# Attention's q, k and v products from split to unsplit float32, and each score tile as two 64-row matmuls over halves of the keys

**Trace summary.** One profiled execution on the slowest core, in us unless ns is written; L12 is line 12 of the kernel. 1 busy time (PEld: TensorE's weight loads), 2 busy tenths in 40 slices (PEclk: granted clock), 3 DMA queues, 4 the chain that ended last, 5 costly groups with the idle time before them and its releaser, 6 DMA issues. The chain is left out here.

```text
span 1832.5 us, 33654 instructions
## 1 busy us (share of the span) xinstructions
PE 1546.3 (84%) x9069; PEld 1063.1 (58%) x9071; DVE 1184.9 (65%) x2633; ACT 898.2 (49%) x2080; POOL 741.8 (40%) x1008
## 2 busy tenths in 40 slices
PE   2799999999999999999999999999945399989800
PEld 1566666665666666566666666666623387766600
DVE  5666666667666666766667666666666665666853
ACT  2665666565666656566666656666634131111100
POOL 0433433333343443334344333433300377727475
PEclk6899999999999999999999999999977699999955
DMA  3600000000000000000000000000022114646432
GB/s 100 276 1 1 0 0 0 1 2 3 1 0 0 0 1 1 3 1 0 0 0 1 2 1 1 0 0 0 1 68 71 34 58 127 184 133 174 139 80 58
DMA packets 86665, 69.64 MB, mean 38 GB/s; under 512 B 7552, under 2 KB 78752, under 8 KB 86560
## 3 DMA queue, kind: packets, MB, share of 16 engines
q1 hardware_dynamic: 78080, 50.64, 8.9%
q0 software_dynamic: 8192, 16.79, 3.3%
q10 hardware_dynamic: 288, 0.92, 0.1%
HBM read 32.67 MB, written 35.65 MB: 37 GB/s over the span
## 5 line engine op out<-in xcount | busy, mean ns | idle before, releaser
L387 POOL TENSOR_SCALAR probs<-probs,row_inv 128x512 f32<-128x512 f32 (+7 forms) x512 | 391.1, 764 | 765.3 <-DVE row_inv L725 753.7
L647 ACT ACTIVATE probs<-ps_s,neg_max 128x512 f32<-128x512 f32 (+7 forms) x512 | 381.4, 745 | 322.9 <-DVE neg_max L737 317.7
L737 DVE TENSOR_REDUCE neg_max<-ps_s 128x1 f32<-128x512 f32 (+7 forms) x512 | 386.5, 755 | 184.0 <-PE ps_s L445 175.9
L457 PE MATMUL ps_pt<-ident,probs 128*128 128x128 f32 x2304 | 343.1, 276 | 6.0 <-ACT pt L588 5.6
L442 PE MATMUL ps_s<-k_st,q_hi 128*128 128x512 f32 (+2 forms) x768 | 312.8, 407 | 26.9 <-ACT probs L647 14.2
L457 PEld LDWEIGHTS ps_pt<-ident,probs 128*128 128x128 f32 x2304 | 268.9, 141 | 91.0 <-issue 36.2
L445 PE MATMUL ps_s<-k_st,q_lo 128*128 128x512 f32 (+2 forms) x768 | 309.1, 403 | 0.0
L474 PE MATMUL ps_o<-pt,v_two 128*64 128x512 f32 (+3 forms) x1536 | 289.9, 498 | 0.0
L588 DVE COPY pt<-ps_pt 128x128 f32<-128x128 f32 (+3 forms) x384 | 185.1, 482 | 84.7 <-PE ps_pt L457 78.9
L588 ACT COPY pt<-ps_pt 128x512 f32<-128x512 f32 (+3 forms) x384 | 203.5, 530 | 44.1 <-PE ps_pt L457 44.1
L442 PEld LDWEIGHTS ps_s<-k_st,q_hi 128*128 128x128 f32 x768 | 145.2, 189 | 124.2 <-issue 63.5
(11 more groups left out here) (214 smaller groups left out, 2253.2 us busy)
## 6 DMA issues: line engine op xcount, KB each, us to landing
sorted_h<-zeros SPq DMA_DIRECT2D x24, 512.0 KB, 5.5
rows<-sorted_h SPq DMA_DIRECT2D x48, 256.0 KB, 3.3
sorted_y<-y_rows SPq DMA_DIRECT2D x48, 256.0 KB, 2.2
xs<-in_L_attn_x_BSE SPq DMA_DIRECT2D x4, 512.0 KB, 7.1
raw<-in_L_ffn_gate_w SPq DMA_DIRECT2D x8, 256.0 KB, 3.1
raw<-in_L_ffn_up_w SPq DMA_DIRECT2D x8, 256.0 KB, 3.7
raw<-in_L_ffn_down_w SPq DMA_DIRECT2D x8, 256.0 KB, 4.3
sorted_h<-h,slot POOLq DMA_INDIRECT x128, 2.2
```

What stands on the lines that cost most here:

```text
L387: nc.gpsimd.tensor_scalar(pr, pr, row_inv[:, k:k + 1], 1.0, ALU.mult, ALU.mult).then_inc(norm_done, 1)
L457: last = tr(ps_pt[e][:, k, :], probs[:, u % (LAG + 1), (k0 + k) * P:(k0 + k + 1) * P], ident[:])
L647: nc.scalar.activation(probs[:, k, 0:n], ps_s[:, i % 2, 0:n], ACT.Exp, bias=neg_max[:, k:k + 1], accum_out=row_sum[:, k:k + 1]).then_inc(e ...
L737: nc.vector.tensor_reduce(neg_max[:, k:k + 1], ps_s[:, i % 2, 0:n], AX.X, ALU.max, negate=True).then_inc(max_done, 1)
```

**Timings so far.**

| what | value |
|---|---|
| measured, median of 3 | 1837.18 us |
| the profiled execution, its span | 1832.5 us |
| mean granted TensorE clock | 0.933 |
| busy: TensorE, weight loads, DVE, ACT, POOL | 1546.3, 1063.1, 1184.9, 898.2, 741.8 us |
| TensorE records (matmul) | 9069 |

**Reference program.**

```python
def _L0_attn_ref(x_BSE, w_q, w_k, w_v, w_o):
    q_BSHK = jnp.einsum('BSE,EHK->BSHK', x_BSE, w_q)
    k_BMHK = jnp.einsum('BSE,EHK->BSHK', x_BSE, w_k)
    v_BMHK = jnp.einsum('BSE,EHK->BSHK', x_BSE, w_v)
    Kq = q_BSHK.shape[-1]
    logits_BSHM = jnp.einsum('BSHK,BMHK->BSHM', q_BSHK, k_BMHK) / math.sqrt(Kq)
    ...
    mask = jnp.where(qpos >= mpos, 0.0, -jnp.inf)[None, :, None, :]
    probs_BSHM = jax.nn.softmax(logits_BSHM + mask, axis=3)
    out_BSHK = jnp.einsum('BSHM,BMHK->BSHK', probs_BSHM, v_BMHK)
    return jnp.einsum('BSHK,EHK->BSE', out_BSHK, w_o)
...
    h = _layernorm(x, axis=-1) * (1 + ca) + sa
    x = x + ga * _L0_attn_ref(h, L0_attn_w_q, L0_attn_w_k, L0_attn_w_v, L0_attn_w_o)
    h = _layernorm(x, axis=-1) * (1 + cb) + sb
    x = x + gb * _L0_ffn_ref(h, L0_ffn_router_w, ...)
```

**Patch.** The float32r parts are gone: h transposed, w_q, w_k, w_v, q and k are kept once, in float32, and each product is one float32 matmul. The score of a query tile against its keys becomes two matmuls over 64 rows each. q stands twice, in rows 0 to 63 and in rows 64 to 127; of each block of 128 keys the first 64 stand in rows 0 to 63 of k_half and the other 64 in rows 64 to 127. Each half writes its own bank. The mask is added by two small bf16 matmuls, one for each half. The reduction and the exponential read both banks through a three-level view, and the exponential writes the columns back in order. The k projection puts its two halves of keys on 64 output rows each; there are 6 projection units per pair instead of 8, copied out by DVE or ACT alone (before: ACT the high part, then DVE the remainder). The projections go to ps_p, the values to ps_o.

```diff
+QK_PARTS = 6
 VALUES_AT = (14, UNITS + 4)
 OUTPUT_AT = (UNITS + 4, UNITS + 7)
 H_AT, HT_AT = 0, 5
-FINISH_AT = 12
+FINISH_AT = 14
...
         wkq = sb("wkq", [P, 2, HK])
-        wv_hi, wv_lo = sb("wv_hi", [P, HK], F32R), sb("wv_lo", [P, HK], F32R)
+        wv = sb("wv", [P, HK])
         wot = sb("wot", [P, PAIRS, D])
-        w_raw = sb("w_raw", [P, 2, KQ])
-        w_hi, w_lo = sb("w_hi", [P, 2, 2, 2, KQ], F32R), sb("w_lo", [P, 2, 2, 2, KQ], F32R)
+        w_k, w_q = sb("w_k", [P, 2, KQ]), sb("w_q", [P, 2, 2, KQ])
         wo_pair = sb("wo_pair", [P, D])
-        ident_bf, mask_bf = sb("ident_bf", [P, P], BF16), sb("mask_bf", [P, P], BF16)
+        mask_rows, mask_bf = sb("mask_rows", [P, P], BF16), sb("mask_bf", [P, P], BF16)
...
-        ht_hi, ht_lo = sb("ht_hi", [P, S], F32R), sb("ht_lo", [P, S], F32R)
+        ht = sb("h_t", [P, S])
         attn_t = sb("attn_t", [P, S])
 
         v_two = sb("v_two", [P, TILES, 2, P])
-        k_st = sb("k_st", [P, 2, 2, S], F32R)
-        q_hi, q_lo = sb("q_hi", [P, 2, 2, S], F32R), sb("q_lo", [P, 2, 2, S], F32R)
+        k_half = sb("k_half", [P, 2, 2, S // 2])
+        q_two = sb("q_two", [P, 2, 2, S])
         probs = sb("probs", [P, LAG + 1, S])
...
-            kind, ch = ((0, 0), (0, 1), (1, 1), (1, 0))[j % 4]
-            return j // 4, kind, slice(ch * BANK, (ch + 1) * BANK)
+            return ((0, "k", 0), (0, "q", 1), (1, "k", 0), (1, "q", 1), (0, "q", 0), (1, "q", 0))[j]
+
+        def blocks_by_half(bank_pair, n):
+
+            return bank_pair.rearrange("p (h c) -> p h c", h=2)[:, :, 0:n * KQ]
...
                 def stage_weights(it, p, hd):
 
-                    n = it * 2 + hd
-                    wait(proj_full, it * 8 + hd * 4 + 4)
-                    nc.gpsimd.tensor_copy(w_raw[:], wkq[:, :, bass.ds(p * P + hd * KQ, KQ)]).then_inc(w_raw_done, 1)
-                    wait(w_raw_done, n + 1)
-                    twice = w_raw[:].unsqueeze(2).to_broadcast([P, 2, 2, KQ])
-                    nc.gpsimd.tensor_copy(w_hi[:, hd], twice).then_inc(w_hi_done, 1)
-                    wait(w_hi_done, n + 1)
-                    nc.gpsimd.tensor_tensor(w_lo[:, hd], twice, f32(w_hi[:, hd]), ALU.subtract).then_inc(w_ready, 1)
-                    wait(w_ready, n + 1)
+                    wait(proj_full, it * QK_PARTS + QK_PARTS)
+                    at = bass.ds(p * P + hd * KQ, KQ)
+                    nc.gpsimd.tensor_copy(w_k[:, hd], wkq[:, 0, at]).then_inc(w_ready, 1)
+                    for half in range(2):
+                        nc.gpsimd.tensor_copy(w_q[:, hd, half], wkq[:, 1, at]).then_inc(w_ready, 1)
...
-                def split_matmul(dst, l_hi, l_lo, r_hi, r_lo):
-
-                    mm(dst, l_hi, r_hi, start=True, stop=False)
-                    mm(dst, l_hi, r_lo, start=False, stop=False)
-                    return mm(dst, l_lo, r_hi, start=False, stop=True)
-
                 def project(it, j, dst):
 
-                    hd, kind, cs = head_and_kind(j)
-                    if j % 4 == 0:
-                        pe.wait_ge(w_ready, it * 2 + hd + 1)
-                    split_matmul(dst, w_hi[:, hd, kind].rearrange("p a k -> p (a k)"),
-                                 w_lo[:, hd, kind].rearrange("p a k -> p (a k)"), ht_hi[:, cs], ht_lo[:, cs]
-                                 ).then_inc(proj_full, 1)
+                    hd, kind, ch = head_and_kind(j)
+                    if kind == "k":
+                        pe.wait_ge(w_ready, it * 6 + hd * 3 + 3)
+                        keys = ht[:].rearrange("p (b h c) -> p h b c", h=2, c=KQ)
+                        for half in range(2):
+                            last = mm(dst[half * KQ:(half + 1) * KQ, :].rearrange("p (b c) -> p b c", c=KQ), w_k[:, hd],
+                                      keys[:, half], start=True, stop=True)
+                    else:
+                        last = mm(dst, w_q[:, hd].rearrange("p a k -> p (a k)"), ht[:, ch * BANK:(ch + 1) * BANK],
+                                  start=True, stop=True)
+                    last.then_inc(proj_full, 1)
 
                 def project_v(at, i, dst):
 
                     for t in range(2):
                         ts = slice((2 * i + t) * P, (2 * i + t + 1) * P)
-                        cs = bass.ds(at, 2 * P)
-                        last = split_matmul(dst[:, t * 2 * P:(t + 1) * 2 * P], ht_hi[:, ts], ht_lo[:, ts],
-                                            wv_hi[:, cs], wv_lo[:, cs])
+                        last = mm(dst[:, t * 2 * P:(t + 1) * 2 * P], ht[:, ts], wv[:, bass.ds(at, 2 * P)],
+                                  start=True, stop=True)
                     last.then_inc(v_full, 1)
 
                 def scores(it, u, par):
 
                     t, hd = tile_of(u), u % 2
                     pe.wait_ge(exp_done, it * UNITS + u + 1)
-                    qs = slice(t * P, (t + 1) * P)
-                    at = 0
-                    for width in scores_width(t):
-                        dst = ps_s[:, u % 2, at:at + width]
-                        ks = k_st[:, par, hd, at:at + width]
-                        mm(dst, q_hi[:, par, hd, qs], ks, start=True, stop=False)
-                        if at <= t * P < at + width:
-                            mm(ps_s[:, u % 2, t * P:(t + 1) * P], ident_bf[:], mask_bf[:], start=False, stop=False)
-                        last = mm(dst, q_lo[:, par, hd, qs], ks, start=False, stop=True)
-                        at += width
+                    banks = ps_s[:, u % 2].rearrange("p (h c) -> p h c", h=2)
+                    halves = [slice(0, KQ), slice(KQ, P)]
+                    for half, rows in enumerate(halves):
+                        mm(banks[:, half, 0:(t + 1) * KQ], q_two[rows, par, hd, t * P:(t + 1) * P],
+                           k_half[rows, par, hd, 0:(t + 1) * KQ], start=True, stop=True)
+                    for half, rows in enumerate(halves):
+                        last = mm(banks[:, half, t * KQ:(t + 1) * KQ], mask_rows[rows, :], mask_bf[rows, rows],
+                                  start=False, stop=True, skip_group_check=True)
                     last.then_inc(s_full, 1)
...
                     for i in range(UNITS):
-                        if i == 0 and place != FIRST:
-                            pe.wait_ge(qk_ready, it * 8 + 7)
-                        elif i == (0 if place == FIRST else 2):
-                            pe.wait_ge(qk_ready, it * 8 + 8)
+                        if i < 3:
+                            for e in range(2):
+                                pe.wait_ge(k_q_done[e], it * 3 + i + 1)
                         scores(it, i, par)
                         j = i - QK_AT
-                        if 0 <= j < 8 and place != LAST:
-
-                            if j >= 2:
-                                pe.wait_ge(qk_ready, it * 8 + 8 + j - 1)
-                            if j == 7 and place == OPENING:
-                                pe.wait_ge(x_done, b * CH)
-                            project(it + 1, j, ps_qk[j])
+                        if 0 <= j < QK_PARTS and place != LAST:
+
+                            if j == 0:
+                                pe.wait_ge(acc_done, it * 2 + 1)
+                            else:
+                                pe.wait_ge(k_q_done[(j - 1) % 2], (it + 1) * 3 + (j - 1) // 2 + 1)
+                            project(it + 1, j, ps_p[:])
                         f = i - V_AT
                         if 0 <= f < FILLS and par == 0:
                             if f == 0:
-                                pe.wait_ge(acc_done, it * 2 + 1)
+                                pe.wait_ge(ot_done, it * 2 + 1)
                             else:
                                 pe.wait_ge(v_done, it * 2 + f)
-                            project_v(p * P, f, ps_p[:])
+                            project_v(p * P, f, ps_o[:])
+                        if i == OUTPUT_AT[0] - UNITS and place in (INNER, TURN, LAST):
+                            pe.wait_ge(x_added, b * CH + 1)
+                        if i == OUTPUT_AT[1] - UNITS and place == TURN:
+                            pe.wait_ge(ht_ready, b * CH + 2 * CH)
...
-                def high_part(it, par, j, src):
-                    hd, kind, cs = head_and_kind(j)
-                    act.wait_ge(proj_full, it * 8 + j + 1 + 8)
-                    if kind == 0:
-                        ins = nc.scalar.copy(k_st[:, par, hd, cs], src)
-                    else:
-
-                        ins = nc.scalar.mul(q_hi[:, par, hd, cs], src, KQ ** -0.5)
-                    ins.then_inc(hi_done, 1)
+                def q_out(it, par, j, src):
+                    hd, _, ch = head_and_kind(j)
+                    act.wait_ge(proj_full, it * QK_PARTS + j + 1 + QK_PARTS)
+                    nc.scalar.mul(q_two[:, par, hd, ch * BANK:(ch + 1) * BANK], src, KQ ** -0.5).then_inc(k_q_done[1], 1)
...
-                        if 0 <= i - QK_AT < 8 and place != LAST:
```

(135 more changed lines are left out.)

**After the run.** Change in run time: +2.5%.

The changed kernel takes 1882.64 us (median of 4 runs, 1879.68 to 1883.30) against 1836.45 us before (4 runs): a ratio of 1.0252, 95% interval 1.0237 to 1.0266. It is 46 us slower where 57 us less were forecast.

A forecast was written before the change was run, and what follows sets the result against it. TensorE was taken to bound attention; scores 2.1 us less, projections 0.3 less and values 0.3 more gave 2.1 us less per pair, 67 us over 32 pairs. Counting 57 us, with some lost to waits, it predicted 1780 us, range 1735 to 1830.

The forecast's parts named there:

- That TensorE bounds the stage: Attention stage: TensorE busy 279 to 281 us of each 290 us at clock 0.99 to 1.00, other engines under 70%.
- the 38 us given for it: Attention stage: one pair of heads takes about 38 us, and 32 pairs follow one another.
- That the two 64-row halves run side by side: Score matmuls: the two 64-row halves share the array like the 64-column value products, so 1024 keys stream for 0.86 us.
- halves that do not overlap: Scores: without any overlap they grow by 7.7 us per pair, ending near 2030 us; chance of any slower result 0.13.
- The sum of streams for the scores, 12.6 to 10.5 us per pair: Scores and mask in the pair loop: unsplit float32 on two 64-row halves takes 2.1 us less per pair.
- The 0.4 us for four weight loads: Narrowest score tiles: estimated to take 0.4 us, for four weight loads.
- The price of the old scores: Split scores before: 0.23 us per 512-column pass, 0.45 us for both 256-column passes with mask; 12.6 us per pair.
- Projections of q and k, 0.3 us less per pair: q and k projections: 24 passes of 0.23 us, 5.5 us, become six units of 0.86 us, 5.2 us.
- Values, 0.3 us more per pair: v projection: six passes of 0.12 us, 0.72 us per unit, become 0.86 us, two units per pair.
- The shorter queues of DVE and ACT: Evacuations in the pair loop: DVE and ACT lose five each per pair, which shortens their queues; no separate size given.

**Why the prediction was wrong.**

The forecast was 1780 us, 57 us less than before; the kernel took 1882.64 us, 46 us more. The main cause is that each score tile now sits on 64-row tiles between transposes and projections on 128-row tiles, so TensorE changes its tile shape where it did not before, on the way into about 12 of every 16 score tiles and on the way out of about 13. On the way in nothing starts for 0.09 us and the first passes take 0.10 us longer, with a weight load that begins 0.002 us before its matmul (median) instead of 0.107 us in the run with scores over 128 rows; on the way out the next matmul starts 0.09 us later. Two variants of the changed kernel with a single score product and a single mask matmul for each tile, with equal columns and instructions and different in the rows of the tile alone, take 1889.41 us (64 rows) and 1805.59 us (128 rows). They isolate the shape and are no replacements: the one leaves out half of the keys, the other adds the scores of the two halves up. In the kernel before, the small mask matmul put on 64 rows, and nothing else, costs 93 us (1930.35 us). Against the changed kernel itself, scores over 128 rows save 77 us; the rest of the change with them in place is 32 us faster than the kernel before. 77 less 32 is the 45 us of the outcome.

- **That TensorE bounds the stage: right.** After the change DVE and ACT had 30 and 21 us less to do in 290 us, TensorE was busy for 281 us of them at a clock of 1.00, and the time followed TensorE's sequence: the attention stage went from 1276.9 to 1325.4 us. A pair of heads takes 39.9 us on average in the trace before; the 38 us given for it enter no term.
- **That the two 64-row halves run side by side: right.** With one of the two halves left out nothing became faster (1889.41 us), and a tile's starts kept their distances. In nearly all records the second half's pass starts 0.006 to 0.007 us behind the first's. The prediction saw its main risk in halves that do not overlap, with a time near 2030 us; it was the wrong risk.
- **The sum of streams for the scores, 12.6 to 10.5 us per pair: this step failed.** It names the streams of the passes and, for the narrowest tiles, four weight loads; it names nothing for what a change of shape costs at a tile's edges. The terms that it names add up to 8.9 us (0.86 us for the widest tile, less with the width, at least 0.4 us); the other 1.6 us of the 10.5 us, 0.1 us per tile, is not itemised. The 0.4 us for four weight loads is the author's estimate, and no run shows it as a term: the narrowest tile took 0.40 us to the next block's start, and 0.20 us behind transposes in the run with scores over 128 rows, so the other 0.20 us was a cost of its 64-row shape. The widest tile took 1.09 us to the next block's start. Measured over the middle of the trace, scores and mask went from 13.15 to 12.33 us, and the unchanged transposes rose from 8.29 to 10.24 us: the gap in front of a score tile is counted with them and makes 0.93 us of that (with scores over 128 rows they hold 9.31 us; for the rest see the next point). At one tile: five transposes are followed after 0.64 us instead of 0.55 us, the first pair of passes takes 0.43 us instead of 0.32 us for 192 columns, with a load that begins at the matmul's start instead of 0.11 us before it, and the way from the mask to the end of the projection behind it takes 1.09 us instead of 0.97 us. That is 0.32 us for one tile where all of it is exposed, and 0.15 us on average (77 us over 512 tiles), since four of sixteen tiles follow a block that has another shape anyway, three of sixteen stand in front of one, and some of the time would go to waits for ScalarE.
- **The price of the old scores was too high as well.** A pass of the old scores was recorded 0.03 us after the start of the last transpose in front of it, whose columns take 0.109 us (the median distance between the starts of two transposes); in the run with float32 scores over 128 rows the record follows after 0.11 us. So the old tile of 256 columns, read as 0.45 us from its recorded start, seems to have had 0.08 us of the transpose in it; this is read from the records, and no run tests it alone. Twelve tiles of a pair follow transposes: 1.0 us per pair, which is about half of the forecast saving. It would explain why even the 128-row form of the scores, whose blocks fell by the forecast 2.1 us (13.15 to 11.01 us), won only 1.0 us per pair (32 us in all): the transposes took 1.0 us more (8.29 to 9.31 us).
- **Projections of q and k, 0.3 us less per pair: missed.** A unit was priced at its stream of 0.86 us and took 0.96 us (q) or 1.01 us (k): 5.96 us per pair against 5.83 us before. The k projection stands on tiles of 64 columns since the change, since each half of the keys lands on 64 output rows, and that is a new shape itself: it starts 0.12 us behind the mask also where the scores stand on 128 rows, and the q projection there 0.03 us.
- **Values, 0.3 us more per pair: right.** They went from 1.45 to 1.79 us per pair. With this part alone changed in the kernel before, it took 1845.16 us, 7.7 us more, or 0.24 us per pair.
- **The shorter queues of DVE and ACT: real, with no gain to be seen.** Both had less to do, as counted; no run prices that alone, and TensorE was as busy as before.

The sign of the missed cost was in the trace before. Its products on 64-column tiles start a median of 0.20 us behind the last transpose, whose columns take 0.11 us (here the third transpose starts at 494.46):

```profile
494.24 0.49 PE L457 MATMUL ps_pt<-ident,probs 128*128 128x128 f32 x3
494.65 1.94 PE L474 MATMUL ps_o<-pt,v_two 128*64 128x512 f32 x8
```

**What to carry to other kernels.**

Price a small tile shape by its two borders as well as by its stream: read, from last start to first start, what stands between a block of one tile shape and a block of another, and multiply by the number of blocks. Here the 64-row tiles cost 77 us against 128-row tiles that stream the same columns (though not for the same result). That halves would pay where many of them follow one another in one shape is what the border costs suggest; no run here shows it. When blocks are costed from record starts, check what the block in front still streams at that start (here 0.08 us), and compare the sum of all blocks, not one kind alone, since a gap shows up in the block in front of it.

**What the runs showed of the hardware.**

- A single bf16 matmul of 128 columns on 64 rows between float32r passes on 128 rows costs 0.23 us more at the tile than on 128 rows, though it streams no more than the 128-row one; for 512 of them the kernel took 93 us more (1930.35 us against 1837.48 us).
- The busy share does not show such gaps: TensorE reads 281 us of 290 us in the changed kernel and 279 us before, while fewer tiles pass in the same time (between 200 and 1300 us 425 score tiles against 441).
- Once the shape is set, the weight load of a float32 pass on 64 rows stays hidden: the load of the second pass of 192 columns begins 0.16 us before its matmul (500.28 and 500.44), and that pass takes 0.16 us to the mask, as it does over 128 rows (513.89 to 514.05); the first takes 0.27 us. The narrowest tile took 0.40 us in all.
